# Two-part scan, sum and evacuation in edge pass 1, and an earlier low part in edge pass 0, in a two-layer graph attention kernel

### What is the reference?

```python
def attention0(x, edge_index, W, att_src, att_dst, bias):      # 8 heads of 256
    h = (x @ W).reshape(N, H, C)
    e = leaky_relu(a_src[src] + a_dst[dst], 0.2)
    e = exp(e - segment_max(e, dst)[dst])
    alpha = e / (segment_sum(e, dst)[dst] + EPS)
    return segment_sum(h[src] * alpha[:, :, None], dst).mean(axis=1) + bias

def attention1(feat, src, dst, W, ...):                        # 4 heads of 64
    ft = (feat[:, :-16] @ W).reshape(N, H, D)
    e = leaky_relu((s_src + p_src)[src] + (s_dst + p_dst)[dst], 0.2)
    ex = exp(e - segment_max(e, dst)[dst])
    a = ex / segment_sum(ex, dst)[dst]
    return segment_sum(ft[src] * a[:, :, None], dst).reshape(N, H * D) + feat

x = x + attention0(relu(layernorm(x)), ...)
x = x + attention1(relu(layernorm(x)), ...)
```

### Which lines change?

In edge pass 1 the factor, the scan, the first and the last of the three additions, and the evacuation are each two instructions or groups, one for PSUM banks 4 and 5 (columns 0 to 3, or features 0 to 127 for factor and scan) and one for banks 6 and 7 (columns 4 to 6, features 128 to 255), with a semaphore count for each. The scatter of column 4 waits for the second part. In edge pass 0 `lower` for the next column stands behind the fourth head, ahead of `invert`, and no longer behind the sixth.

```diff
--- before.py
+++ after.py
@@ -1639,6 +1639,7 @@
                     head(2)
                     v.drain()
                     head(3)
+                    lower(i, k + 1) if k < K - 1 else lower(i + 1, 0)
                     ago(i, k, 1, invert)
                     v.drain()
                     head(4)
@@ -1649,7 +1650,6 @@
                         take_weights(i + 1, 0)
                     v.drain()
                     head(5)
-                    lower(i, k + 1) if k < K - 1 else lower(i + 1, 0)
                     for h in range(6, H):
                         v.drain()
                         head(h)
@@ -1818,8 +1818,19 @@
 
             return region[:, pair.start * IN:pair.stop * IN]
 
-        def add(region, rows, **group):
-            for pair in PAIRS:
+        SIDES = [(PAIRS[0:2], slice(0, H // 2), slice(0, IN // 2)), (PAIRS[2:], slice(H // 2, H), slice(IN // 2, IN))]
+
+        def factors(side):
+
+            feats = SIDES[side][2]
+            return high_banks[:, feats.start * (HALF + 1):feats.stop * (HALF + 1)]
+
+        def side_columns(side):
+            pairs = SIDES[side][0]
+            return slice(pairs[0].start, pairs[-1].stop)
+
+        def add(region, rows, pairs=PAIRS, **group):
+            for pair in pairs:
                 mm = nc.tensor.matmul(columns(region, pair), T.ident[:, :], rows[:, pair, :], **group)
             return mm
 
@@ -1830,7 +1841,7 @@
             def body(i):
                 for b in range(2):
                     at, cols = slice(b * HALF, (b + 1) * HALF), bass.ds((2 * i + b) * HALF, HALF)
-                    after(sp, summed, i, 2, b - 1, mark["sp"])
+                    after(sp, summed, i, 4, 2 * b - 2, mark["sp"])
                     sp.dma_start(us[:, at, :], ulist[:, cols, :]).then_inc(u_in[b], 16)
                     sp.dma_start(fs[:, at, :], flist[:, cols, :]).then_inc(f_in[b], 16)
             looped(nc, sp, trips, body)
@@ -1852,8 +1863,9 @@
 
             def scatter(i, b):
                 after(pool, out_listed, i, 2, b + 1, mark["pool"])
-                after(pool, summed, i, 2, b + 1, mark["pool"])
                 for c in range(HALF):
+                    if c in (side_columns(0).start, side_columns(1).start):
+                        after(pool, summed, i, 4, 2 * b + (1 if c == 0 else 2), mark["pool"])
                     pool.indirect_dma_start(
                         out=out_rows[:, :], out_offset=bass.IndirectOffsetOnAxis(ap=outs[:, b, c:c + 1], axis=0),
                         in_=out[:, b * HALF + c, :], in_offset=None, bounds_check=N + SPARE - 1,
@@ -1885,12 +1897,19 @@
             act.wait_ge(cleared, 1)
             trips = trips_of(act)
 
-            def take_sum(i, b):
-                at = slice(b * HALF, (b + 1) * HALF)
-                after(act, added, i, 2, b + 1, mark["act"])
-                after(act, scattered[b], i, 16 * HALF, 0, mark["act"])
-                act.activation(out[:, at, :].rearrange("p c f -> p (c f)"), high_banks[:, 0:IN * HALF],
-                               ACT.Copy).then_inc(summed, 1)
+            def take_sum(i, b, side):
+                cols = side_columns(side)
+                after(act, added, i, 4, 2 * b + side + 1, mark["act"])
+                if side == 0:
+                    after(act, scattered[b], i, 16 * HALF, 0, mark["act"])
+                act.activation(out[:, b * HALF + cols.start:b * HALF + cols.stop, :].rearrange("p c f -> p (c f)"),
+                               columns(high_banks, cols), ACT.Copy).then_inc(summed, 1)
+
+            def take_sum_ago(i, b, side):
+                if b:
+                    take_sum(i, 0, side)
+                elif not (isinstance(i, int) and i == 0):
+                    take_sum(i - 1, 1, side)
 
             def half(i, b):
                 at = slice(b * HALF, (b + 1) * HALF)
@@ -1901,13 +1920,12 @@
                 after(act, maxed, i, 2, b + 1, mark["act"])
                 act.activation(exps[:, :, :, :], args[:, :, :, :], ACT.Exp).then_inc(exped, 1)
 
-                if b:
-                    take_sum(i, 0)
-                elif not (isinstance(i, int) and i == 0):
-                    take_sum(i - 1, 1)
-                after(act, summed, i, 2, b, mark["act"])
-                act.activation(by_cols_and_head(high_banks, HALF + 1), over_head(args[:, 2, :, :]),
-                               ACT.Exp).then_inc(factored, 1)
+                for side, (_, hs, _) in enumerate(SIDES):
+                    take_sum_ago(i, b, side)
+                    after(act, summed, i, 4, 2 * b - 1 + side, mark["act"])
+                    act.activation(factors(side).rearrange("p (h d c) -> p h d c", h=H // 2, c=HALF + 1),
+                                   args[:, 2, hs, :].rearrange("p h (o c) -> p h o c", o=1)
+                                   .broadcast_to([P, H // 2, D, HALF + 1]), ACT.Exp).then_inc(factored, 1)
                 after(act, inverted, i, 2, b + 1, mark["act"])
                 act.activation(by_cols_and_head(low_banks, HALF), over_head(inv[:, :, :]), ACT.Copy).then_inc(spread, 1)
 
@@ -1915,7 +1933,9 @@
                 half(i, 0)
                 half(i, 1)
             looped(nc, act, trips, body)
-            take_sum(act.value_load(T.trips[0:1, 1:2], min_val=1, max_val=limit - 1), 1)
+            end = act.value_load(T.trips[0:1, 1:2], min_val=1, max_val=limit - 1)
+            for side in range(2):
+                take_sum(end, 1, side)
             held(act, maxed, 2 * trips + 1, mark["act"])
             act.activation(scale[:, :, :, :], scale_args[:, :, :, :], ACT.Exp).then_inc(exped, 1)
 
@@ -1927,12 +1947,14 @@
             def half(i, b):
                 at = slice(b * HALF, (b + 1) * HALF)
                 after(te, u_in[b], i, 16, 16, mark["pe"])
-                after(te, scanned, i, 2, b + 1, mark["pe"])
-                add(high_banks, us[:, at, :], start=True, stop=False)
+                for side in range(2):
+                    after(te, scanned, i, 4, 2 * b + side + 1, mark["pe"])
+                    add(high_banks, us[:, at, :], SIDES[side][0], start=True, stop=False)
                 after(te, selfed, i, 2, b + 1, mark["pe"])
                 add(high_banks, self_part[:, :, :], start=False, stop=False)
                 after(te, timed, i, 2, b + 1, mark["pe"])
-                add(high_banks, normal[:, :, :], start=False, stop=True).then_inc(added, 1)
+                for side in range(2):
+                    add(high_banks, normal[:, :, :], SIDES[side][0], start=False, stop=True).then_inc(added, 1)
 
             def body(i):
                 half(i, 0)
@@ -2060,9 +2082,11 @@
                 v.tensor_tensor(self_spot, self_gain[:, :, :], inv[:, :, :], ALU.mult).then_inc(inverted, 1)
                 v.tensor_tensor(head_ml[:, :, :], head_ml[:, :, :], picked[:, :, :], ALU.add)
 
-                after(v, factored, i, 2, b + 1, mark["dve"])
-                v.tensor_tensor_scan(flat(acc[:, :, :]), high_banks, flat(scaled[:, :, :]), 0.0,
-                                     ALU.mult, ALU.add).then_inc(scanned, 1)
+                for side in range(2):
+                    feats = SIDES[side][2]
+                    after(v, factored, i, 4, 2 * b + side + 1, mark["dve"])
+                    v.tensor_tensor_scan(flat(acc[:, feats, :]), factors(side), flat(scaled[:, feats, :]), 0.0,
+                                         ALU.mult, ALU.add).then_inc(scanned, 1)
                 after(v, f_in[b], i, 16, 16, mark["dve"])
                 after(v, spread, i, 2, b + 1, mark["dve"])
                 v.tensor_tensor(self_part[:, :, :].rearrange("p c (h d) -> p c h d", h=H),
```

### What did one profiled run look like?

How to read it: one execution, slowest core, us unless ns; L and a number is a source line. 1 busy time by engine, 2 the same in 40 slices (tenths; PEclk the granted TensorE clock), 3 DMA queues, 4 the chain that set the end, 5 groups by cost and what they waited for, 6 DMA issues and landing times. The chain is left out here.

```text
span 3500.8 us, 56270 instructions
## 1 busy us (share of the span) xinstructions
PE 2693.4 (77%) x11735; PEld 2000.5 (57%) x11735; DVE 2653.0 (76%) x7396; ACT 1485.7 (42%) x3837; POOL 2017.7 (58%) x2041
## 2 busy tenths in 40 slices
PE   0089999689888602999999999999999925565554
PEld 0068888566666502877777777777777712222222
DVE  7777787699999646777777777777777747777775
ACT  0078888588888600333333333333333313333331
POOL 0055455377777734666666666566666646666665
PEclk9999999899999855999999999999999967777776
DMA  1179999588888602444444444444444444555554
GB/s 61 43 293 356 349 351 350 203 304 299 301 300 302 216 3 89 123 126 125 124 125 132 126 124 126 125 125 125 127 124 125 131 128 147 194 176 176 182 187 91
DMA packets 253077, 622.44 MB, mean 178 GB/s; under 512 B 52732, under 2 KB 160735, under 8 KB 242120
## 3 DMA queue, kind: packets, MB, share of 16 engines
q1 hardware_dynamic: 169784, 423.82, 33.5%
q0 software_dynamic: 83088, 196.52, 20.9%
HBM read 279.18 MB, written 366.47 MB: 184 GB/s over the span
## 5 line engine op out<-in xcount | busy, mean ns | idle before, releaser
L911 PE MATMUL psum<-r,n_hT 128*128 128x272 f32 (+1 forms) x3128 | 857.3, 397 | 56.7 <-ACT n_hT L871 56.6
L1624 DVE SCALAR_TENSOR_TENSOR e_out<-psum,e_wts,e_out 128x256 f32<-128x256 f32 x1372 | 660.0, 481 | 169.8 <-issue 75.3
L1420 PE MATMUL psum<-w_high,e_high 128*128 128x512 f32 x1568 | 707.5, 451 | 34.1 <-DVE e_low L1579 30.5
L911 PEld LDWEIGHTS psum<-r,n_hT 128*128 128x128 f32 x3128 | 535.9, 191 | 151.6 <-ACT n_hT L871 94.7
L1420 PE MATMUL psum<-w_high,e_low 128*128 128x512 f32 x1568 | 620.4, 396 | 0.0
L1420 PE MATMUL psum<-w_low,e_high 128*128 128x512 f32 x1568 | 617.9, 394 | 0.0
L1335 POOL DMA_INDIRECT heads<-e_fx,e_heads_at x196 | 219.3, 1119 | 356.5 <-DVE e_fx L1597 300.4
L847 POOL TENSOR_TENSOR n_h_base<-n_x,bias_b 128x1280 f32<-128x1280 f32 (+1 forms) x79 | 227.0, 2876 | 298.0 <-DMA hx<-n_h_base 207.7
L1420 PEld LDWEIGHTS psum<-w_high,e_high 128*128 128x128 f32 x1568 | 295.8, 189 | 154.4 <-DVE e_out L1624 110.5
L1823 PE MATMUL psum<-e_us,ident 128*128 128x512 f32 x224 | 163.1, 899 | 275.6 <-DVE e_acc L2064 275.6
L1420 PEld LDWEIGHTS psum<-w_high,e_low 128*128 128x128 f32 x1568 | 295.1, 188 | 69.0
(11 more groups left out here) (436 smaller groups left out, 5019.8 us busy)
## 6 DMA issues: line engine op xcount, KB each, us to landing
hx<-n_h_base SPq DMA_DIRECT2D x78, 1280.0 KB, 5.5
f<-n_out SPq DMA_DIRECT2D x78, 660.0 KB, 6.1
n_x<-in_x_dram SPq DMA_DIRECT2D x78, 640.0 KB, 4.4
n_x<-hx SPq DMA_DIRECT2D x78, 640.0 KB, 5.1
out_dram<-n_base SPq DMA_DIRECT2D x78, 640.0 KB
ulist<-e_fx SPq DMA_DIRECT2D x28, 896.0 KB, 4.0
flist<-e_fx SPq DMA_DIRECT2D x28, 896.0 KB, 4.8
ulist<-e_h POOLq DMA_DIRECT2D x28, 896.0 KB, 7.4
```

The costliest lines, as they stand in the source:

```text
L911: mm = nc.tensor.matmul(s.bank(n), s.hT[:, n % TURNS, k, :], s.R[:, k, :], start=k == 0, stop=k == KC - 1)
L1420: mm = nc.tensor.matmul(T.psum[:, u, :], d[:, k % 2, c, :], w[:, c, u * BANK:(u + 1) * BANK], start=c == 0 and n == 0, stop=c == KC - 1 an ...
L1624: mm = v.scalar_tensor_tensor(out=mine, in0=T.psum[:, h // PER, (h % PER) * S.C0:(h % PER + 1) * S.C0], scalar=w[:, h:h + 1], in1=mine, op ...
```

### How long did it take before?

| | |
|---|---|
| median of 3 runs | 3505.28 us |
| profiled execution: its own time, its span | 3502.53 us, 3500.8 us |
| busy in the span: PE, DVE, ACT, POOL | 77%, 76%, 42%, 58% |
| edge pass 0, 2080 to 2280 us: PE, DVE, ACT, POOL busy | 194.85, 154.40, 62.61, 122.36 us of 200 |
| edge pass 0, granted TensorE clock, DMA share | 1.00, 0.43 |
| edge pass 1, 3100 to 3200 us: PE, DVE, ACT, POOL busy | 59.33, 77.58, 33.25, 68.93 us of 100 |
| edge pass 1, granted TensorE clock, DMA share | 0.75, 0.54 |
| edge pass 1, two neighbouring scans start at | 3098.36 and 3118.79 us |
| edge pass 1, TensorE's additions of one half start at | 3102.92 us |

### What was expected?

After the change VectorE was to bound edge pass 0 and GpSimd's issue of indirect transfers edge pass 1. Gains of 43 + 55 = 98 us gave 3407 us, range 3385 to 3450 us.

### What happened to the run time?

The kernel now needs 3.2% less time.

The changed kernel takes 3393.53 us (median of 4 runs, 3390.27 to 3395.39), against 3504.45 us for the kernel before in the same session. The ratio is 0.9684, with a 95% interval of 0.9667 to 0.9701: 111 us less. The prediction was 3407 us, in a range of 3385 to 3450 us. The profiled execution has a span of 3393.8 us, 107.0 us less than before, so that is what the traces have to explain.

A forecast was written before the change was run, and what follows sets the result against it.

The forecast's parts named there:

- the wait for the low part goes: Edge pass 0: low part moved behind the fourth head is ready over 1 us sooner, ending TensorE's 0.33 us wait.
- VectorE then sets 7.12 us a column, 43 us gained: Edge pass 0: VectorE's unchanged work takes a column from 7.34 to 7.12 us, 0.22 x 196 columns = 43 us.
- the way to a slower end: the norm and the last heads come 0.4 us later: Edge pass 0: if that is VectorE's path, 196 x 0.4 = 78 us come on, about 3528 us; chance of slower 0.03.
- the loop of scan, additions, evacuation and factor shrinks below what GpSimd needs, and GpSimd's 14 indirect transfers set 18.4 us a half: Edge pass 1: closed loop falls from 20.4 to about 15.3 us a half; GpSimd's issue at 18.4 us becomes the limit.
- 2.0 us in each of 28 halves, 55 us: Edge pass 1: gain from each half going from the loop's 20.4 us to GpSimd's 18.4 us, 55 us in all.
- VectorE needs some 17.2 us a half: Edge pass 1: VectorE's work, 17.0 us, with one more scan instruction needs some 17.2 us, below GpSimd's 18.4 us.

### Why was the prediction right, and where a term was too small?

The kernel went from 3504.5 to 3393.5 us, 111 us less, where 98 us less had been forecast. Two independent loops were opened, one in each edge pass, and each part now runs at the pace of another engine.

**Edge pass 0: the wait for the low part goes.** Right, and it was the cause of the gain there. With the low part alone put back behind the sixth head the kernel took 3442.2 us, 48.7 us more. What set the pace was a loop: low part, TensorE's first bank, ScalarE's first head, five more heads on VectorE, next low part. With the low part back behind the sixth head, a small copy added in this loop cost 34.7 us; the same copy behind the low part cost 5.2 us. So it was the place, not the sum of VectorE's work, that set 7.32 us a column.

**Edge pass 0: VectorE then sets 7.12 us a column, 43 us gained.** The mechanism was right, the size a little small: the column went from 7.32 to 7.08 us, 48.8 us over the stretch. In the changed kernel the small copy added behind the sixth head was paid in full, 24.0 us, so VectorE does set the pace now. The trace of the kernel before charged TensorE's wait with only 30.5 us over all columns. That is less than the gain, because the same loop also showed as VectorE's waits for ScalarE's first head (44.1 us in 1480 to 2700 us) and for TensorE (29.4 us). Counting the period after the change, and not the wait before it, came closer than the wait alone would have.

**Edge pass 0, the way to a slower end: the norm and the last heads come 0.4 us later.** The delay came, and cost nothing. The norm now comes 3.88 us behind the column's first head instead of 3.45 us, in the middle one of 195 columns. But VectorE had as much less to do behind the sixth head, so the last two heads moved by only 0.1 us and the column became shorter.

**Edge pass 1: the loop of scan, additions, evacuation and factor shrinks below what GpSimd needs, and GpSimd's 14 indirect transfers set 18.4 us a half.** Right. The half went from 20.4 to 18.4 us, GpSimd showed no idle time beyond the 0.30 us ahead of each transfer, and in two thirds of the halves VectorE waited for gathered rows in place of factors. With half the bytes in every gather the kernel took 3393.6 us, no change; with one scatter of seven left out, 3360.2 us, 33.3 us less, and the waits for gathered rows were gone from the stretch read. So it is the number of transfers that GpSimd issues, not the bytes.

**Edge pass 1: 2.0 us in each of 28 halves, 55 us.** This is the term that was too small: with the low part put back, edge pass 1 alone had brought 60.3 us by the medians, 60.9 us by the profiled executions. A little of it is arithmetic: 28 x 2.0 is 56, and with the 20.43 and 18.39 us that were read it is 57. The rest is a lead that was left out of the sum. Rows gathered ahead let VectorE run the first nine periods at its own 17.0 us instead of GpSimd's 18.4 us, which is 12.8 us beyond 27 x 2.04 us and makes the 67.8 us between the first and the last scan. GpSimd, having fallen behind, gave 7.8 us back with its scatters after the last scan.

**VectorE needs some 17.2 us a half.** Right. It shows where GpSimd does not hold VectorE up: 17.0 us on average in the first nine periods of the changed kernel, and 17.1 us with one scatter left out.

### What carries over to other kernels?

Splitting a buffer cycle into two parts pays down to the pace of the next engine, so read every engine's work in one period, with the fixed pause ahead of each instruction, before the cycle itself: here 20.4 us of loop stood over 18.4 us of GpSimd and 17.1 us of VectorE, and that gap was the gain. Where an engine's waits look small (VectorE's were 73.5 us of 1220), the order of its instructions can still be what limits: an operation that another engine waits for belongs at the earliest place where its inputs are ready. A small operation added once on either side of the suspected link tells a loop (34.7 against 5.2 us) from a sum. An engine that is the limit can start with a lead and pay for it at the end (nine periods of 17.0 us, then 18.4 us): read more than one period before multiplying.

### What did the runs show of the hardware?

- The time that GpSimd spends on an indirect gather of 128 rows did not depend on the bytes: 1018 ns for 136 elements a row and 1020 ns for 264, with 0.30 us of pause ahead of each.
- A scan of 128x1024 took 2.27 us and one of 128x2048 4.42 us; two of them back to back, 4.47 us. Cutting a scan in two cost 0.05 us.
- A 128x128 copy on VectorE, shown as 0.22 us busy, delayed the next head by 0.12 us when it stood between two heads, ahead of a drain, and a column by 0.18 us when it stood ahead of the reciprocal; 0.21 us had been expected.
